# One leaf load per five blocks, queries turned beside the second tree, and a step between attention products and turned weights in a routed feed-forward kernel

## The chip, the cores and the metric

One core of a Trainium2 chip runs the whole program. The metric is the device time of one execution in microseconds; lower is better. Several executions are timed and their median is given; one more is taken with the profiler.

## The reference

64 images of 96 x 96 x 3 are cut into 36 patches each, embedded into 256 numbers, and a class token is put ahead, so that each image has 37 rows. A linear attention block (16 heads, no softmax) is added, and then a second block, which is the part the change touches: the rows are normalised and go through three "fast feed-forward" trees, one each for queries, keys and values, and a softmax attention within the image follows:

```python
for _ in range(DEPTH):                        # four levels: one of 16 leaves
    score = jnp.einsum('nd,nd->n', xf, node_w[cur]) + node_b[cur]
    cur = 2 * cur + 1 + (score >= 0).astype(jnp.int32)
leaf = cur - N_NODES
hidden = relu(xf @ w1[leaf] + b1[leaf])       # 256 -> 64
out = hidden @ w2[leaf] + b2[leaf]            # 64 -> 256
...
attn = softmax(q k^T / sqrt(256)); h = h + attn v
```

## The kernel before, in words

Three images make a tile of 112 rows; there are 22 tiles, handled in six groups of four (the last has two). The first half of the program (to about 440 us) embeds, does the linear attention, routes every row through the three trees and computes for each row a slot in a list sorted by leaf. The change does not touch it.

The second half works by tree. For each tree GpSimd scatters the 22 tiles of normalised rows into a sorted list in memory (`xs`, L506, an indirect DMA per tile). A tree's list has 35 blocks of 128 rows, each block of one leaf; the leaf of every block is an integer in `leaf_row`. Five blocks are a chunk, so a tree has 7 chunks and the three have 105 blocks in 21 chunks. SP loads chunks into `xs_sb` (three buffers, L403) and stores results `y_sb` to `ys` (two buffers, L410); a store waits until VectorE has copied the chunk's last block, and the load of the third chunk ahead stands behind it in SP's order. The third tree's weights (`load_weights(2)`, L394 and L395, some 2 MB) are issued in the same order, just before the first load of that tree.

TensorE runs one loop over steps s (L1360). In step s it turns the tokens of block s (`turn_tokens`, L1290, two transposes), multiplies block s-1 by its first weights (`up`, L1300, four matmuls), and multiplies block s-2 by its second weights (`down`, L1313, two matmuls). The leaf is only known at run time: `down` loads it from `leaf_row` into a register with `value_load` (L1309), which checks its bounds, and the register addresses the second weights. ScalarE has a loop of its own (L675): in step s it copies block s's first weights from the leaf's place to one of four buffers (`stage_weights`, L643, with a register load of its own at L640), does the ReLU of block s-1 (L651), and then the step's attention work. VectorE (L1011) evicts the turned tokens (L974) and the results (L982), and then does its attention work. Each engine works strictly in the order of its program.

After a tree's last store has landed, GpSimd gathers the results back to image order, one indirect DMA per tile (L510), into `q_got`, `k_got` and `v_got`. Queries and keys are needed turned (256 features on the partitions). `late_step` (L341) says which attention work hangs on which step: from step 80 on, each group takes four steps, queries' turn (`turn_qk`, L1327), keys' turn (the same line), products (`attend`, L1337), turn of the exponentials (`turn_probs`, L1345). Turned queries and keys are evicted by VectorE (L989) and ScalarE (L659) into a buffer `qkT` of one group, through two PSUM banks that products and turned probabilities use as well. Between products and `turn_probs` stand VectorE's scaling and maximum (L996 to L1004) and ScalarE's exponentials (L666). The first queries' turn waits for all 22 gathers of queries, each keys' turn for the gathers of its group. At the end, when the third tree's results are stored, 22 gathers of values, the products with the probabilities (L1354) and the sum with the residual close the program.

Of the kernel before, what the change touches and what calls it, by code (L numbers as in the profile page):

```python
# [11 lines left out]
GT = 4  # L12
# [17 lines left out]
CHUNK = 5  # L30
# [34 lines left out]
XS_BUFS, W_BUFS, XT_BUFS, H_BUFS, Y_BUFS = 3, 4, 3, 3, 2  # L65
# [9 lines left out]
AT_QKT = AT_Y + Y_BUFS * CHUNK * D  # L75
AT_SOFT = AT_QKT + 2 * KD * W
# [7 lines left out]
def build_program(nc, x, weights, pos, tok, ident, cols, bo, bv, mask, mask_bias, steer, prefix, node_w, thr, iota, w1, w2, out):  # L84
# [9 lines left out]
    with ExitStack() as ctx:  # L94
# [28 lines left out]
        qkT = over("qkT", AT_QKT, [128, 2, KD, W])  # L123
# [134 lines left out]
        q_in = sem("q_in")  # L258
# [90 lines left out]
        def _(sp):  # L349
# [88 lines left out]
        def _(pool):  # L438
# [80 lines left out]
            for t in range(TILES):  # L519
                gather(q_got, 0, t, q_in)  # L520
# [10 lines left out]
        def _(act):  # L531
# [102 lines left out]

            def stage_weights(i):
# [4 lines left out]
                leaf = act.value_load(leaf_row[0:1, i:i + 1], min_val=0, max_val=LEAVES - 1)  # L640
# [34 lines left out]
            for s in range(NBLOCKS + 1):  # L675
# [5 lines left out]
                if step in (0, 1):  # L681
                    key_copy(g, step)
                elif step == 2:
                    exps(g)
                elif step == 3:
                    probs_out(g)
# [3 lines left out]
        def _(dve):  # L690
# [293 lines left out]
            def query_copy(g, which):  # L984
                dve.wait_ge(qk_turned, 2 * (2 * g + which) + 1)
                if g and which == 0:
                    dve.wait_ge(att_done, g)
                n = width(g) * R
                nc.vector.tensor_copy(qkT[:, which, 0, 0:n], banks[6][:, 0:n]).then_inc(qkT0_ready, 1)  # L989
# [21 lines left out]
            for s in range(NBLOCKS + 2):  # L1011
# [5 lines left out]
                if step_of in (0, 1):  # L1017
                    query_copy(g, step_of)
                elif step_of == 2:
                    softmax_in(g)  # L1020
                elif step_of == 3:
# [16 lines left out]
        def _(pe):  # L1038
# [264 lines left out]

            def down(i):
# [4 lines left out]
                leaf = pe.value_load(leaf_row[0:1, i:i + 1], min_val=0, max_val=LEAVES - 1)  # L1309
# [6 lines left out]
            def turn_qk(g, which):  # L1316
# [149 lines left out]
```

## Time and profile before

| | us |
|---|---|
| median of 3 runs | 709.89 |
| lowest and highest run | 708.56, 711.27 |
| the profiled execution | 708.35 |
| its span, first to last instruction | 706.3 |
| TensorE matmuls busy | 589.1 (83%) |
| VectorE busy | 390.5 (55%) |
| ScalarE busy | 234.7 (33%) |
| GpSimd busy | 203.7 (29%) |

Times in the rows are counted from the start of the span. A busy share is a mean over stages that have different limits, so the stages have to be read one by one. PE is TensorE's matmuls and PEld its weight loads, DVE is VectorE, ACT ScalarE, POOL GpSimd, SP the engine that issues most DMAs; a q behind an engine's name marks its instruction queue (register loads, DMA issues). "issue" stands where an engine sat idle and nothing that the profile shows released it. Matmul starts can be relied on more than their ends, which are modelled.

### The profile page before, as it was taken

How to read it: one execution, taken by the hardware profiler on the slowest of the kernel's cores; microseconds unless marked ns; L12 is line 12 of the kernel's file. 1: busy time of each engine (PE TensorE's matmuls, PEld its weight loads, DVE VectorE, ACT ScalarE, POOL GpSimd, SP SyncE). 2: the span in 40 equal slices, each digit the busy share in tenths (PEclk: the TensorE clock that was granted, in tenths of full speed). 3: DMA queues.
4: the chain of work that ended last, by engine and by line, in shares of the span. 5: the costliest groups of instructions: out<-in, count | busy, mean ns of one | idle time of the engine just before them, and what ended most of it. 6: DMA issues, size and time to landing. Idle time of an engine off the chain costs nothing.

```text
span 706.3 us, 12406 instructions
## 1 busy us (share of the span) xinstructions
PE 589.1 (83%) x4535; PEld 526.3 (75%) x4535; DVE 390.5 (55%) x870; ACT 234.7 (33%) x524; POOL 203.7 (29%) x171
## 2 busy tenths in 40 slices
PE   4699999999999999999999986007888869777653
PEld 4699999998999899989999884006767757766532
DVE  5684667466656757485757664504555545455322
ACT  4361334133412342233323331003444434454300
POOL 2140013002300321031007410577774603700073
PEclk9899999999999999999999998558999999999867
DMA  9799002000010001000000007137897996541245
GB/s 323 254 388 389 15 1 71 10 1 1 9 72 1 1 1 40 1 2 0 2 1 1 1 7 238 60 94 243 279 273 245 281 273 220 177 154 39 75 133 152
DMA packets 56693, 79.95 MB, mean 113 GB/s; under 512 B 4249, under 2 KB 47625, under 8 KB 56057
## 3 DMA queue, kind: packets, MB, share of 16 engines
q1 hardware_dynamic: 50300, 64.02, 28.0%
q0 software_dynamic: 6336, 15.15, 6.9%
q8 instruction: 38, 0.62, 0.4%
q14 instruction: 19, 0.16, 0.1%
HBM read 41.54 MB, written 37.62 MB: 112 GB/s over the span
## 4 chain that ended last, share of the span: by engine, by line
PE 71%; DVE 7%; POOL 6%; DMA 6%; issue 5%; ACT 3%; SPq 1%; ACTq 0%; POOLq 0%; DVEq 0%
PE bank L1091 14%; PE bank L1132 8%; PE bank L1080 8%; PE bank L1049 7%; PE bank L1313 7%; PE bank L1104 7%; PE bank L1300 5%; PE bank L1120 5%; POOL xs L506 3%; PE bank L1290 3%; POOL over_v_got L510 3%; DMA over_xs<-xs 2%; PE bank L1161 1%; PE bank L1327 1%; PE bank L1337 1%
## 5 line engine op out<-in xcount | busy, mean ns | idle before, releaser
L1091 PE MATMUL bank<-sb_xT,sb_arena 128*128 128x448 f32 (+1 forms) x576 | 120.5, 355 | 3.4 <-DVE sb_v_sb L753 2.1
L561 ACT ACTIVATE sb_q_pad<-bank,sb_cols_sb 64x448 fp32r<-64x448 f32 (+1 forms) x96 | 57.5, 599 | 159.2 <-PE bank L1091 158.6
L1091 PEld LDWEIGHTS bank<-sb_xT,sb_arena 128*128 128x128 f32 x576 | 98.8, 189 | 12.8 <-issue 3.8
L763 DVE SCALAR_TENSOR_TENSOR sb_q_pad<-bank,sb_cols_sb,sb_q_pad 64x448 fp32r<-64x448 f32 (+1 forms) x96 | 61.8, 644 | 65.2 <-ACT sb_q_pad L561 64.0
L1313 PE MATMUL bank<-over_w,over_hid 65*128 x210 | 71.7, 424 | 11.2 <-issue 8.3
L982 DVE COPY over_y<-bank 128x256 f32<-128x256 f32 x105 | 44.6, 424 | 64.3 <-PE bank L1313 64.3
L1290 PE MATMUL bank<-sb_id_sb,over_xs 128*128 128x128 f32 x210 | 41.9, 283 | 43.3 <-DMA over_xs<-xs 43.3
L506 POOL DMA_INDIRECT xs<-over_xn_all,sb_x_raw x66 | 62.3, 944 | 40.8 <-DVE sb_x_raw L961 21.0
L1132 PE MATMUL bank<-sb_arena,sb_pairT 128*112 128x256 f32 x528 | 73.6, 287 | 0.0
L1132 PEld LDWEIGHTS bank<-sb_arena,sb_pairT 128*112 128x112 f32 x528 | 64.5, 175 | 6.1 <-issue 0.4
L1080 PE MATMUL bank<-sb_arena,sb_xT 128*112 128x256 f32 x528 | 67.7, 285 | 1.5 <-DVE sb_xT L746 1.4
L1290 PEld LDWEIGHTS bank<-sb_id_sb,over_xs 128*128 128x128 f32 x210 | 29.7, 148 | 52.0 <-DMA over_xs<-xs 43.8
L1080 PEld LDWEIGHTS bank<-sb_arena,sb_xT 128*112 128x112 f32 x528 | 64.6, 179 | 2.0 <-issue 1.7
L974 DVE COPY over_xsT<-bank 128x256 f32<-128x256 f32 x105 | 43.9, 418 | 39.7 <-PE bank L1290 39.7
L1300 PE MATMUL bank<-over_xsT,over_w 128*65 128x128 f32 x420 | 65.6, 280 | 0.1
L1104 PE MATMUL bank<-sb_q_pad,sb_k_high 128*112 128x224 f32 x352 | 58.3, 269 | 0.3 <-DVE sb_s_sb L781 0.3
L1049 PE MATMUL bank<-sb_arena 128*112 128x256 f32 x396 | 49.4, 287 | 8.9 <-DVE sb_arena L694 8.9
L651 ACT ACTIVATE over_hid<-bank,over_w 65x128 f32<-65x128 f32 x105 | 37.6, 358 | 56.3 <-PE bank L1300 54.7
L1049 PEld LDWEIGHTS bank<-sb_arena 128*112 128x112 f32 x396 | 48.4, 181 | 8.9 <-issue 8.9
L452 POOL TENSOR_TENSOR sb_arena<-sb_x_raw,sb_arena 128x1344 fp32r<-128x1344 f32 x9 | 29.1, 3236 | 88.4 <-ACT sb_arena L542 88.4
L1104 PEld LDWEIGHTS bank<-sb_q_pad,sb_k_high 128*112 128x112 f32 x352 | 51.4, 175 | 2.3 <-issue 0.8
L459 POOL TENSOR_TENSOR sb_xn<-sb_h_all,sb_mean 112x1024 f32<-112x1024 f32 x4 | 7.6, 1894 | 157.5 <-DVE sb_rstd L817 157.5
(108 smaller groups left out, 883.3 us busy)
## 6 DMA issues: line engine op xcount, KB each, us to landing
xs<-sb_xT SPq DMA_DIRECT2D x3, 4480.0 KB, 26.1
over_xs<-xs SPq DMA_DIRECT2D x21, 640.0 KB, 6.8
ys<-over_y SPq DMA_DIRECT2D x21, 640.0 KB, 4.2
sb_x_raw<-x SPq DMA_DIRECT2D x11, 672.0 KB, 6.2
sb_h_all<-weights SPq DMA_DIRECT2D x9, 512.0 KB, 5.9
over_w<-w SPq DMA_DIRECT2D x3, 1056.0 KB
over_w<-w SPq DMA_DIRECT2D x3, 1040.0 KB
out<-over_out SPq DMA_DIRECT2D x5, 448.0 KB, 3.7
```

The lines of the kernel that those rows point to most:

```text
L506: nc.gpsimd.indirect_dma_start(xs[tree][:, :], bass.IndirectOffsetOnAxis(ap=slots[:, tree, t:t + 1], axis=0), xn_all[0:R, t, :], None).the ...
L561: last = nc.scalar.activation(q_pad[rows, 0, j % 2, 0:nt, half, :], qk_banks(nt, j)[0][rows, 0:nt * R].rearrange("p (t r) -> p t r", r=R), ...
L763: last = nc.vector.scalar_tensor_tensor(q_pad[rows, 1, j % 2, 0:nt, half, :], qk_banks(nt, j)[0][rows, 0:nt * R].rearrange("p (t r) -> p t ...
L982: nc.vector.tensor_copy(y_sb[:, c % Y_BUFS, at, :], down_ps[i % 2][:, 0:D]).then_inc(y_ready, 1)
L1049: last = nc.tensor.matmul(embed_bank(nt, t // 2)[0:R, t % 2 * D:(t % 2 + 1) * D], arena[:, at:at + R], tok_w(k, b), start=(k == n == 0), s ...
L1080: last = nc.tensor.matmul(bank[0:R, t % 2 * D:(t % 2 + 1) * D], xT[:, a, k, t * R:(t + 1) * R], in_w(WV, k, quarter * D, D, b), start=(n = ...
L1091: last = nc.tensor.matmul(bank[:, 0:nt * R], in_w(at, k, 128 * j, 128, a), xT[:, b, k, 0:nt * R], start=(n == 0), stop=(n == 5))
L1104: last = nc.tensor.matmul(s_ps[t // 2][0:R, t % 2 * 2 * R:(t % 2 + 1) * 2 * R], (k_low if a else k_high)[:, j % 2, t * R:(t + 1) * R], q_p ...
L1132: last = nc.tensor.matmul(wo_acc[t // 2][0:R, t % 2 * D:(t % 2 + 1) * D], pairT[:, j % 2, a, t * R:(t + 1) * R], out_w(WO, j, 0, D, b), st ...
L1290: last = nc.tensor.transpose(turned_ps[i % 2][:, k * B:(k + 1) * B], xs_sb[:, c % XS_BUFS, at, k * 128:(k + 1) * 128], id_sb[:, :])
L1300: last = nc.tensor.matmul(hid_ps[i % 2][0:UP_COLS, 0:B], w_sb[:, i % W_BUFS, k * UP_COLS:(k + 1) * UP_COLS], xsT[:, i % XT_BUFS, k, :], st ...
L1313: nc.tensor.matmul(down_ps[i % 2][:, 0:D], hid[0:UP_COLS, i % H_BUFS, :], w2_sb[tree][0:UP_COLS, bass.ds(leaf * D, D)], start=True, stop=T ...
```

## The change

1. `leaves_of` loads five leaves with one instruction into five registers, at the first block of each chunk, on ScalarE and on TensorE, without the bounds check. `stage_weights` and `down` take their block's register from that list.
2. The queries have steps of their own in `late_step`: group g's turn is in step 59 + 2g, so steps 59, 61, ... 69, beside the second tree, and waits for the gathers of its own group (a semaphore for each group). The third tree's attention steps begin at 79 instead of 81: keys in step 79 + 4g, products in the next, then a step without attention work, then the turn of the probabilities.
3. Turned queries and keys are written back over `q_got` and `k_got` (the buffer `qkT` goes); one semaphore step, after both halves have been turned, releases both copies.
4. The room goes to a fourth token buffer (`XS_BUFS`), so a load is issued four chunks ahead, and `load_weights(2)` is issued after the store of chunk 10 instead of chunk 11, still just before the third tree's first load.

```diff
-XS_BUFS, W_BUFS, XT_BUFS, H_BUFS, Y_BUFS = 3, 4, 3, 3, 2
+XS_BUFS, W_BUFS, XT_BUFS, H_BUFS, Y_BUFS = 4, 4, 3, 3, 2
...
+        QUERIES, KEYS, ATTEND, PROBS = range(4)
+
         def late_step(s):
-            p = s - (TREES - 1) * BLOCKS - 10
-            return (p // 4, p % 4) if 0 <= p < 4 * GROUPS else (None, None)
+            p = s - BLOCKS - 24
+            if 0 <= p < 2 * GROUPS:
+                return (p // 2, QUERIES) if p % 2 == 0 else (None, None)
+            p = s - 2 * BLOCKS - 9
+            if 0 <= p < 4 * GROUPS and p % 4 != 2:
+                return p // 4, (KEYS, ATTEND, None, PROBS)[p % 4]
+            return None, None
+
+        def turned_over(got, tiles, k):
+            return got[:, tiles, k * R:(k + 1) * R]
+
+        def leaves_of(engine, i):
+            _, found = nc.values_load_multi_w_load_instructions(
+                leaf_row[0:1, i:i + CHUNK], engines=[engine], min_val=0, max_val=LEAVES - 1,
+                skip_runtime_bounds_check_because="a sum of sixteen comparisons, with a minimum against fifteen")
+            return found
...
-                if c + XS_BUFS == 2 * CHUNKS:
+                if c == CHUNKS + 3:
                     sp.wait_ge(scattered[2], 16 * TILES)
                     load_weights(2)
...
-                gather(q_got, 0, t, q_in)
+                gather(q_got, 0, t, q_in[t // GT])
...
-                leaf = act.value_load(leaf_row[0:1, i:i + 1], min_val=0, max_val=LEAVES - 1)
+                if i % CHUNK == 0:
+                    staged_leaf[:] = leaves_of(act.engine, i)
+                leaf = staged_leaf[i % CHUNK]
...
-            def key_copy(g, which):
-                act.wait_ge(qk_turned, 2 * (2 * g + which) + 2)
-                if g and which == 0:
-                    act.wait_ge(att_done, g)
+            def second_half(got, g, turns):
+                act.wait_ge(qk_turned, turns)
                 n = width(g) * R
-                nc.scalar.activation(qkT[:, which, 1, 0:n], banks[7][:, 0:n], ACT.Copy).then_inc(qkT1_ready, 1)
+                nc.scalar.activation(turned_over(got, tiles_of(g, 0, width(g)), 1),
+                                     banks[7][:, 0:n].rearrange("p (t r) -> p t r", r=R), ACT.Copy).then_inc(qkT1_ready, 1)
...
-                leaf = pe.value_load(leaf_row[0:1, i:i + 1], min_val=0, max_val=LEAVES - 1)
+                if i % CHUNK == 0:
+                    down_leaf[:] = leaves_of(pe.engine, i)
+                leaf = down_leaf[i % CHUNK]
                 pe.wait_ge(hid_ready, i + 1)
...
+            def turn_queries(g):
+                pe.wait_ge(q_in[g], 16 * width(g))
+                if g:
+                    pe.wait_ge(qkT0_ready, g)
+                    pe.wait_ge(qkT1_ready, g)
+                turn_rows(q_got, g)
+
+            def turn_keys(g):
+                pe.wait_ge(k_in[g], 16 * width(g))
+                if g == 0:
+                    pe.wait_ge(qkT0_ready, GROUPS)
+                    pe.wait_ge(qkT1_ready, GROUPS)
+                else:
+                    pe.wait_ge(pt_ready, g)
+                turn_rows(k_got, g)
```

`turn_rows` holds the same eight transposes as `turn_qk` did; the copies on VectorE (`first_half`) are changed in the same way as `second_half`, and `attend` reads the turned queries and keys from `q_got` and `k_got`.

## Rows read from the trace of the kernel before

**Rows 1.** Busy time by stage: stretch, its length, each engine, clock, DMA share, GB/s.

```profile
479.80:576.60 96.80, 87.85 (x552) 71.03 (x552) 51.97 (x138) 44.77 (x137) 57.31 (x62) 0.98 0.86 266
576.60:581.80 5.20, 0.00 (x0) 0.00 (x0) 0.41 (x1) 0.31 (x1) 0.00 (x0) 0.75 0.94 252
581.80:601.50 19.70, 17.38 (x104) 14.48 (x104) 9.92 (x25) 8.03 (x24) 7.77 (x9) 0.89 0.69 218
601.50:666.10 64.60, 51.90 (x382) 44.87 (x382) 33.80 (x83) 31.74 (x109) 12.75 (x14) 0.95 0.35 109
666.10:706.30 40.20, 16.09 (x44) 10.22 (x44) 10.04 (x23) 0.00 (x0) 20.51 (x22) 0.69 0.48 142
```

**Rows 2.** TensorE's timeline over the first two trees: start, length, line, operation, [idle before <- releaser].

```profile
483.26 0.80 PE L1313 MATMUL bank<-over_w,over_hid 65*128 x2
...
539.59 0.65 PE L1313 MATMUL bank<-over_w,over_hid 65*128 x2
...
540.79 0.69 PE L1313 MATMUL bank<-over_w,over_hid 65*128 x2
...
542.67 0.69 PE L1313 MATMUL bank<-over_w,over_hid 65*128 x2 [0.53 <-issue]
...
575.93 0.61 PE L1313 MATMUL bank<-over_w,over_hid 65*128 x2
...
581.84 0.69 PE L1290 MATMUL bank<-sb_id_sb,over_xs 128*128 128x128 f32 x2 [5.29 <-DMA over_xs<-xs]
...
585.30 0.97 PE L1313 MATMUL bank<-over_w,over_hid 65*128 x2
```

**Rows 3.** TensorE's timeline: the first keys' turn, and one group of four steps.

```profile
601.54 0.99 PE L1327 MATMUL bank<-sb_id_sb,over_k_got 112*128 112x112 f32 x8 [1.43 <-DMA over_k_got<-ys,sb_x_raw]
...
633.47 0.93 PE L1327 MATMUL bank<-sb_id_sb,over_q_got 112*128 112x112 f32 x8
...
634.24 0.38 PE L1290 MATMUL bank<-sb_id_sb,over_xs 128*128 128x128 f32 x2
...
635.33 0.93 PE L1327 MATMUL bank<-sb_id_sb,over_k_got 112*128 112x112 f32 x8
...
642.13 0.60 PE L1345 MATMUL bank<-sb_id_sb,over_probs 112*112 112x112 f32 x4 [2.11 <-ACT over_probs L666]
...
643.78 0.93 PE L1327 MATMUL bank<-sb_id_sb,over_q_got 112*128 112x112 f32 x8
```

**Rows 4.** The line of `down`'s register load, 490 to 576 us: count, ns min/median/max.

```profile
L1309 PEldq TENSOR_LOAD <-sb_x_raw x62: 296/308/1204, 489.7 to 575.0; - x62
L1309 PEldq FUSED_REGOPS  x62: 151/151/151, 490.1 to 575.4; - x62
```

**Rows 5.** The waits, 479.8 to 576.6 us: us in total, times, longest.

```profile
PEld bank L1313 <- issue: 16.3, 35, 1.1
...
PE bank L1313 <- issue: 6.3, 13, 0.9
```

**Rows 6.** The chain that ended last, 567 to 602 us: start, length, what.

```profile
567.36 2.11 SPq L394
...
570.01 11.78 DMA over_xs<-xs
...
595.00 6.49 DMA over_k_got<-ys,sb_x_raw
```

**Rows 7.** GpSimd's timeline, the last scatter.

```profile
527.51 0.94 POOL L506 DMA_INDIRECT xs<-over_xn_all,sb_x_raw  x1 [0.30 <-issue]
```

**Rows 8.** Busy time as in the first group, one stretch within a chunk.

```profile
541.00:545.50 4.50, 3.97 (x26) 3.24 (x26) 2.30 (x7) 2.06 (x7) 3.28 (x5) 1.00 1.04 345
```

**Rows 9.** The page's DMA issues: count, KB each, median us to landing.

```profile
ys<-over_y SPq DMA_DIRECT2D x21, 640.0 KB, 4.2
```

**Rows 10.** ScalarE's timeline in the same attention group.

```profile
641.98 0.30 ACT L643 ACTIVATE over_w<-over_w 128x132 f32 x1
```

**Rows 11.** The waits, 576.6 to 666.1 us.

```profile
PE bank L1313 <- issue: 2.0, 6, 0.6
```

More of the change, by code:

```diff
@@ L257, in build_program @@
         y_out = [sem(f"y_out{i}") for i in range(Y_BUFS)]
-        q_in = sem("q_in")
+        q_in = [sem(f"q_in{g}") for g in range(GROUPS)]
         k_in = [sem(f"k_in{g}") for g in range(GROUPS)]
@@ L632, in _ @@
             turned2(GROUPS - 1, 1)
+            staged_leaf = []
             def stage_weights(i):
@@ L680, in _ @@
                 g, step = late_step(s)
-                if step in (0, 1):
-                    key_copy(g, step)
-                elif step == 2:
+                if step == QUERIES:
+                    second_half(q_got, g, g + 1)
+                elif step == KEYS:
+                    second_half(k_got, g, GROUPS + g + 1)
+                elif step == ATTEND:
                     exps(g)
-                elif step == 3:
+                elif step == PROBS:
                     probs_out(g)
@@ L982, in y_copy, with first_half @@
                 nc.vector.tensor_copy(y_sb[:, c % Y_BUFS, at, :], down_ps[i % 2][:, 0:D]).then_inc(y_ready, 1)
[L984 to L987, printed above, removed]
+            def first_half(got, g, turns):
+                dve.wait_ge(qk_turned, turns)
                 n = width(g) * R
-                nc.vector.tensor_copy(qkT[:, which, 0, 0:n], banks[6][:, 0:n]).then_inc(qkT0_ready, 1)
+                nc.vector.tensor_copy(turned_over(got, tiles_of(g, 0, width(g)), 0),
+                                      banks[6][:, 0:n].rearrange("p (t r) -> p t r", r=R)).then_inc(qkT0_ready, 1)
             def softmax_in(g):
@@ L1302, in up @@
                 last.then_inc(up_done, 1)
+            down_leaf = []
             def down(i):
@@ L1314, in down, with turn_rows @@
                                  w2_sb[tree][0:UP_COLS, bass.ds(leaf * D, D)], start=True, stop=True).then_inc(down_done, 1)
[L1316 to L1324 removed]
+            def turn_rows(got, g):
                 for k in range(KD):
@@ L1327, in turn_qk @@
                         last = nc.tensor.transpose(banks[6 + k][:, t * R:(t + 1) * R],
-                                                   (k_got if which else q_got)[0:R, g * GT + t, k * 128:(k + 1) * 128],
-                                                   id_sb[0:R, 0:R])
-                    last.then_inc(qk_turned, 1)
+                                                   got[0:R, g * GT + t, k * 128:(k + 1) * 128], id_sb[0:R, 0:R])
+                last.then_inc(qk_turned, 1)
+            def turn_queries(g):
[12 more added lines that the diff above has]
+                turn_rows(k_got, g)
             def attend(g):
-                pe.wait_ge(qkT0_ready, 2 * g + 2)
-                pe.wait_ge(qkT1_ready, 2 * g + 2)
+                pe.wait_ge(qkT0_ready, GROUPS + g + 1)
+                pe.wait_ge(qkT1_ready, GROUPS + g + 1)
                 for t in range(width(g)):
                     for k in range(KD):
-                        last = nc.tensor.matmul(banks[6][0:R, t * R:(t + 1) * R], qkT[:, 0, k, t * R:(t + 1) * R],
-                                                qkT[:, 1, k, t * R:(t + 1) * R], start=(k == 0), stop=(k == KD - 1),
+                        last = nc.tensor.matmul(banks[6][0:R, t * R:(t + 1) * R], turned_over(q_got, g * GT + t, k),
+                                                turned_over(k_got, g * GT + t, k), start=(k == 0), stop=(k == KD - 1),
                                                 skip_group_check=True)
```

32 lines of the change are left out of this document (13 added, 19 removed).

## The prediction

> **What bounds the kernel now.** First the busy times by stage [rows 1]. From 479.8 to 666.1 us TensorE works through the 105 blocks of the three trees; the 479.8 us before it and the 40.2 us after it (last store, 22 gathers on GpSimd, last products) hold nothing that the change edits, so the time is decided in these 186 us. In the first 96.8 us TensorE is busy 87.85 us at the full clock (0.98 of 2.4 GHz), VectorE 51.97 us, ScalarE 44.77 us, and the DMA engines are at 0.86. So TensorE leads, with transfers close behind. Then 5.2 us with no TensorE work at all, and a last part of 64.6 us where it is busy 51.9 us.
>
> Next TensorE's own timeline [rows 2]. I write t_k for the start of `down(k)`: t0 = 483.26, t67 = 575.93, so 67 steps took 92.67 us, 1.383 us each. Two neighbouring steps show the two kinds: 539.59 to 540.79 is 1.20 us with no gap, 540.79 to 542.67 is 1.88 us with 0.53 us in which nothing that the trace shows is waited for ("issue"). Where `down` is not fed by a fresh register, one step is 1.09 us (634.24 to 635.33) [rows 3]: that is TensorE's floor. What is issued just there is the register load: 308 ns in the median, 1204 ns at the longest, with a bounds check of 151 ns behind it [rows 4], and only then can `down`'s weights load. The waits name the same place: 16.3 us of weight-load idle in 35 cases and 6.3 us of matmul idle in 13 [rows 5].
>
> The third reading is the hole before block 70: TensorE waits 5.29 us for `over_xs` [rows 2], and the chain of work says why: the third tree's weights issued at 567.36 (2.11 us on SP's queue), the tokens behind them at 570.01, 11.78 us to land [rows 6]. After it, 581.84 to t69 = 585.30 holds 1.6 steps of work, 1.75 us at the floor, and takes 3.46: the time is doubled, as at the lower level of the clock, 1.2 GHz, and the mean granted clock of that stage is 0.89 [rows 1, 2].
>
> The last reading is one attention group in the third tree [rows 3]: from one turn of queries to the next 10.31 us for four steps. Queries turn 633.47 to 634.24, 0.77 us; the probabilities' turn at 642.13 waits 2.11 us for the exponentials on ScalarE.
>
> **The change, part by part.**
>
> *Register loads.* On TensorE and ScalarE, 105 loads become 21 and the 105 checks (0.151 us) go. A load of five values is not in the trace. Its lower bound is one load, 0.31 us; its upper bound five, 5 x 0.308 = 1.54 us [rows 4]. I take the lower: it is one instruction, like the row. A single normal load with its check fits almost wholly beside the matmuls already queued (the gapless 1.20 us step), so four steps in five now run at the 1.09 floor, and the fifth stays at about 1.20: 1.11 on the mean by TensorE alone. ScalarE is ahead by up to four staged weights, so its own load hides there.
>
> The Trainium skill (Runtime: NRT & Kernel Launch, Instruction fetch mechanics) says that a register load costs about 200 ns per register even in bulk; by that the five would take about 1.0 us, an estimate from that page, and a part of this gain would go. The trace has single registers only, so it neither confirms nor denies it; what five trips would cost is a rival below.
>
> *Transfers at the faster pace.* Each five blocks load 640 KB and store 640 KB, 1.31 MB, and POOL adds a scatter or gather of 112 rows of 1 KB every 0.94 + 0.30 us [rows 7], 92 GB/s. Packed tightest the engines moved 345 GB/s (share 1.04) [rows 8]; over the stage 266 at 0.86, that is 309 at a full share [rows 1]. So five blocks need 1310/(345-92) = 5.2 us at best and 1310/(309-92) = 6.0 at worst: 1.04 to 1.21 us a step. Between the floors 1.09 and 1.21 I take 1.17, near the upper end because the packed rate held for 4.5 us only. 67 x (1.383 - 1.17) = **-14.3 us**. Stores have two buffers, land in 4.2 us [rows 9] and have 5.9 us: nothing there.
>
> *Third weights sooner, a fourth token buffer.* The weights and chunk 14's tokens are now both issued after the store of chunk 10 instead of 11, five blocks earlier. From the weights' issue to the tokens' landing took 14.4 us [rows 6]. From the new issue to step 70 there are 13 steps at 1.17, 15.2 us, and the query turns of steps 59 to 67, 3.8 us: 19 us. The hole goes, with some 4 us in hand, and so do the low-clock steps: t67 to t69 falls from 9.37 to 2.34, **-7.0 us**. SP's later stores stand behind the 2.1 us issue, but the next is due five blocks on. In the transfer queue the store of chunk 11 stands behind the weights; block 65's copy waits for it some 9 us after its issue. I put 0 there and keep 1.5 us for the range.
>
> *Queries turned beside the second tree.* Five turns of 0.77 us and one of half that move to steps 59 to 69, where TensorE is busy: **+4.2 us** before t69, and -3.5 us (the five that lay behind the first keys' turn) after it. They pay nothing by themselves. Their gathers can start when the last scatter is issued, 527.51 [rows 7], and tree 0's last store has landed, at t34 = 523 and some 5 us: about 529. 22 at 1.24 us are issued by 556 and landed by 562, while step 69 comes at about 565. The copies on VectorE and ScalarE (0.6 us) fit beside 1.86 us of TensorE work. The copies of both halves now start after all eight transposes; the keys' copies still have a whole step before the products.
>
> *First keys.* They are turned at step 79 instead of 81, but wait for the gathers behind tree 1's last store. That took from t69 = 585.30 to 601.54, 16.2 us [rows 2, 3]; it does not shrink with the steps. The fourth gather took 6.49 us [rows 6] behind a chunk's transfers. I take 15.2, **-1.0 us** (0 to -2.3, were it as quick as a store's 4.2 [rows 9]). TensorE arrives after 8 steps, some 10 us, so a wait of about 5 us takes the place of the 1.43 us one [rows 3], and the low clock follows it as it did at 581.84.
>
> *A step between products and turned weights.* This looks worth 2.11 us a group and is not. In ScalarE's order the exponentials stand ahead of `stage_weights` of the next step: it ran at 641.98 and ended at 642.28 [rows 10], while the turn of the probabilities began at 642.13. The inserted step needs exactly those weights in its `up`. So TensorE does one token turn (0.22 us) more and then waits at `up` for the same exponentials: 0.2 us a group, six groups, -1.2 us.
>
> From the first keys' turn to the end there are 64.6 us [rows 1]. Off: 3.5 queries, 1.2 as above, 2.0 of issue waits in this stage, gone with the loads [rows 11]. On: two steps more after the first keys, 2.2. **-4.5 us**, 60.1.
>
> Sum: -14.3 - 7.0 + 4.2 - 1.0 - 4.5 = -22.6 us. The profiled execution took 708.35 us (its span 706.3), so 685.8. The median of the runs, 709.89, lies 1.5 us above that execution; on its scale 687.3. I forecast 687.
>
> **The rivals.**
>
> 1. *Transfers become the bound.* If stores, loads and gathers pack no better than in the stage now and hold one another up, a step is 1.27: 69 x 0.10 = 6.9 us more, 694. For it: share 0.86 already. Against it: 345 GB/s in a stretch, and TensorE waits for a token chunk only at block 0 and block 70. Chance 0.2.
>
> 2. *Five registers, five trips.* Of a long load with its check, 1.20 + 0.15 us, all but the 0.53 us gap is hidden now [rows 2, 4]: 0.82. Of 1.54 us 0.72 would show in each of 21 chunks, 15 us, 702. The sentence of the Trainium skill named above (Runtime: NRT & Kernel Launch, Instruction fetch mechanics) points this way, with a smaller price. Chance 0.1.
>
> 3. *The other side: five trips under traffic.* The same load at the head of each chunk, on TensorE's sequencer, but each trip as long as the longest row, 5 x 1.204 = 6.0 us, all TensorE standing behind it: 21 x 5.2 = 108 us, about 795. It decides from a load of 1.9 us, where 21 x (1.9 - 0.82) eats the whole 22.6 us. Against it: the loads at multiples of five are issued ahead of the chunk's store. Chance 0.03.
>
> 4. *The change does not do what it says.* The 0.53 us issue gaps may not be the load's. Then a step stays at 1.383, and only the hole and the third tree gain: 687 + 14.3 = 701. Against it: the gap lies where the load is issued. Chance 0.07.
>
> The forecast has 0.6: 678 (a step at the 1.09 floor, 5.4 us; the keys' gather 1.3 us quicker; the third tree's low clock, 0.95 in the mean of 64.6 us [rows 1], worth at most 64.6 x 0.05 = 3 us, absent) to 693. The range goes to 699 to hold rival 1 whole; what is left out is rivals 2 to 4, 0.2.
>
> A measurement of this kernel can tell about 0.5%, 3.5 us, from no change. Faster 0.93: the forecast, rivals 1 and 4, and rival 2 but for a part. Same 0.04: that part, loads of nearly 1.9 us. Slower 0.03: rival 3.
>
> **What would show it.** In the changed profile: 21 register loads on each of two engines at 0.3 to 0.4 us, no checks; t67 near 565, steps of 1.09 to 1.2 without issue gaps; no wait on `over_xs` at block 70; a wait of 3 to 6 us at the first keys' turn; waits of `up` for staged weights, some 2 us in each of six groups, where the wait of the probabilities' turn was. Wrong would be: loads of over 1 us, TensorE waiting for token chunks or VectorE for a store (rival 1), queries' turns waiting for gathers, or the 2.1 us waits truly gone, which would put it near 676.

## The result, and the profile after

The changed kernel took 716.22 us (median of four runs, 715.06 to 718.55); the kernel before, beside it, 709.22 us (706.2 to 711.27). The ratio is 1.01 with a 95% interval of 1.006 to 1.014: 1% slower, where 687 us, some 3% faster, had been forecast. The profiled execution took 716.5 us, its span 714.1 us.

The busy times by stage of the changed kernel, columns as in [rows 1]; the first row is the two first trees up to the hole, the second the hole to the first keys, the third from there to the last block, the last the tail.

```profile
479.60:576.00 96.40, 84.60 (x584) 72.62 (x585) 52.86 (x137) 40.60 (x140) 57.49 (x62) 0.98 0.91 271
576.00:600.80 24.80, 16.31 (x94) 13.52 (x92) 10.50 (x27) 6.83 (x24) 6.31 (x7) 0.84 0.71 226
600.80:674.00 73.20, 57.41 (x362) 51.20 (x362) 31.55 (x82) 29.95 (x108) 14.28 (x16) 0.82 0.29 90
674.00:714.10 40.10, 20.39 (x44) 12.46 (x44) 9.91 (x23) 0.00 (x0) 20.59 (x22) 0.55 0.48 142
```

Against [rows 1] the first stage is no shorter, and the third is 73.2 us for 64.6 (its first 1.9 us are still the wait for the keys) with fewer instructions (362 matmuls against 382), more busy time (57.41 us against 51.90) and a granted clock of 0.82 against 0.95. Fewer matmuls that take longer: that is a clock, not work.

**The loads.** The line of the register load in the whole trace: count, duration in ns min/median/max, first and last start. The two last rows are TensorE's loads alone for blocks 40 and 45.

```profile
L356 ACTq TENSOR_LOAD <-sb_x_raw x21: 542/1128/2435, 446.8 to 662.2; - x21
L356 PEldq TENSOR_LOAD <-sb_x_raw x21: 587/1234/1756, 481.4 to 666.3; - x21
...
L356 PEldq TENSOR_LOAD <-sb_x_raw x1: 587/587/587, 538.3 to 538.3; - x1
...
L356 PEldq TENSOR_LOAD <-sb_x_raw x1: 1232/1232/1232, 544.2 to 544.2; - x1
```

A load of five values costs four times the single one of [rows 4], 1.23 us against 0.308, except at blocks 0, 20, 40, 60, 80 and 100, where it costs about half of that (0.54 to 0.86 us, but 1.02 and 1.76 for two of TensorE's). What it does to the steps is seen in TensorE's timeline: the start of the first `down`, one chunk, and `down(57)`.

```profile
483.05 0.96 PE L1339 MATMUL bank<-over_w,over_hid 65*128 x2
...
516.52 0.62 PE L1322 MATMUL bank<-over_xsT,over_w 128*65 128x128 f32 x4 [1.36 <-DVE over_xsT L995]
516.98 0.60 PE L1339 MATMUL bank<-over_w,over_hid 65*128 x2
...
518.60 0.69 PE L1339 MATMUL bank<-over_w,over_hid 65*128 x2 [0.36 <-issue]
...
519.78 0.60 PE L1339 MATMUL bank<-over_w,over_hid 65*128 x2
...
523.99 0.62 PE L1322 MATMUL bank<-over_xsT,over_w 128*65 128x128 f32 x4 [1.21 <-DVE over_xsT L995]
...
560.92 0.60 PE L1339 MATMUL bank<-over_w,over_hid 65*128 x2
```

Three steps of this chunk run at 1.09 to 1.18 us, as hoped; two pay for the load: 1.62 (516.98 to 518.60), TensorE's own, with a 0.36 us gap, and another with 1.2 to 1.4 us at `up`. The releaser named there, VectorE's copy, is not the true one. The row of ScalarE's own register load for block 25 and then ScalarE's timeline show it:

```profile
L356 ACTq TENSOR_LOAD <-sb_x_raw x1: 2240/2240/2240, 513.5 to 513.5; - x1
```

```profile
516.11 0.31 ACT L663 ACTIVATE over_w<-over_w 128x132 f32 x1 [2.29 <-issue]
...
523.58 0.31 ACT L663 ACTIVATE over_w<-over_w 128x132 f32 x1 [2.14 <-issue]
```

`up` starts 0.41 us after the start of each of these staged weights (516.11 to 516.52, 523.58 to 523.99), while VectorE's copy for the first was done at 515.73. Of the 2.29 us before the first, 2.24 are ScalarE's own register load: it stands ahead of the weights, and `up` needs both them and VectorE's copy. From t0 = 483.05 to 560.92, 57 steps took 77.87 us, 1.366 each. In the trace before, the same 57 steps end at:

```profile
563.37 0.69 PE L1313 MATMUL bank<-over_w,over_hid 65*128 x2 [0.57 <-issue]
```

That is 80.11 us from 483.26, 1.405 each. In these two executions the loads gave 2.2 us, not 12. In the profiles of experiments 2, 6, 7, 8 and 10 below, with the same loads, the 57 steps took 78.0 to 80.3 us, so the gain lies between nothing and 2.2 us.

**The hole has a new cause.** First SP's issues, then the chain that ended last, then VectorE's and TensorE's timelines in the changed kernel.

```profile
558.47 0.52 SPq L410 DMA_DIRECT2D over_w<-w  x1
559.03 1.02 SPq L411 DMA_DIRECT2D over_w<-w  x1
560.15 1.04 SPq L419 DMA_DIRECT2D over_xs<-xs  x1
564.98 0.37 SPq L426 DMA_DIRECT2D ys<-over_y  x1
```

```profile
564.98 14.16 DMA ys<-over_y
```

```profile
579.23 0.42 DVE L1003 COPY over_y<-bank 128x256 f32<-128x256 f32 x1 [6.18 <-DMA ys<-over_y]
```

```profile
580.57 1.11 PE L1322 MATMUL bank<-over_xsT,over_w 128*65 128x128 f32 x4 [4.07 <-DVE over_xsT L995]
581.48 1.06 PE L1339 MATMUL bank<-over_w,over_hid 65*128 x2
...
586.34 0.60 PE L1339 MATMUL bank<-over_w,over_hid 65*128 x2
```

The tokens of block 70 are no longer late. But the store of chunk 11, issued 6.5 us behind the weights' first transfer, landed after 14.16 us (the median store of the kernel before took 4.2 us [rows 9]), VectorE waited 6.18 us for its buffer, TensorE behind it 4.07 us, and the next steps ran at the lower level (`down` 1.06 us for 0.60, `up` 1.06 for 0.60). t69 came at 586.34, 103.29 us after t0, against 102.04 before [rows 2].

**The third tree.** TensorE's timeline:

```profile
602.73 1.75 PE L1346 MATMUL bank<-sb_id_sb,over_k_got 112*128 112x112 f32 x8 [5.56 <-DMA over_k_got<-ys,sb_x_raw]
...
611.72 0.62 PE L1322 MATMUL bank<-over_xsT,over_w 128*65 128x128 f32 x4 [2.14 <-DVE over_xsT L995]
613.76 1.22 PE L1339 MATMUL bank<-over_w,over_hid 65*128 x2 [1.42 <-issue]
...
617.65 1.70 PE L1346 MATMUL bank<-sb_id_sb,over_k_got 112*128 112x112 f32 x8
...
626.00 0.62 PE L1322 MATMUL bank<-over_xsT,over_w 128*65 128x128 f32 x4 [2.14 <-DVE over_xsT L995]
...
627.82 1.06 PE L1322 MATMUL bank<-over_xsT,over_w 128*65 128x128 f32 x4
...
629.53 1.43 PE L1346 MATMUL bank<-sb_id_sb,over_k_got 112*128 112x112 f32 x8
```

The 2.11 us wait of the probabilities' turn [rows 3] has become a 2.14 us wait at `up`, as foreseen, once in each of the five full groups. It comes one step later than foreseen: the inserted step runs freely (its `up` starts at 608.33, its `down` at 608.76), and the `up` that waits belongs to the step behind it. New is what follows: after four of the five waits the granted clock is at its lower level (0.50) for 3.4 to 6.8 us (`up` 1.06 us at 627.82, keys' turn 1.43 and 1.70 us for 0.93). The group shown took 11.88 us (617.65 to 629.53), where the one of [rows 3] took 10.31 with the queries' turn in it; from the first keys' turn to the sixth the mean is 11.8 us a group (to 661.59) against 11.2 before (to 657.46). ScalarE's timeline says that the wait is its order again, the last of the exponentials and then the weights:

```profile
611.23 0.19 ACT L685 ACTIVATION_READ_ACCUMULATOR over_probs<-over_soft_in,sb_neg_max 112x1 f32 x1
611.33 0.30 ACT L663 ACTIVATE over_w<-over_w 128x132 f32 x1
```

The windows view from the first keys' turn to the end of the last `down`, first of the kernel before, then of the changed one:

```profile
601.54:665.85 64.31, 51.69 (x382) 44.86 (x382) 33.80 (x82) 31.74 (x109) 12.71 (x14) 0.95 0.35 110
```

```profile
602.73:673.59 70.86, 57.19 (x362) 51.20 (x362) 31.39 (x81) 29.95 (x108) 12.96 (x14) 0.83 0.29 90
```

In sum, profiled execution against profiled execution: t0 came 0.2 us sooner; from t0 to t69 +1.25 us, to the first keys' turn +0.15, to the end of the last `down` +6.55, the tail (40.5) the same: the 7.8 us between the spans, 706.3 and 714.1.

### The profile page after: what moved, and what is told of

Same layout as the page of the kernel before. It is cut to its first block, busy times and chain, and to the rows that moved or that the text cites. A ratio compares the mean times of both kernels' runs of the same rounds, so it can differ in the third digit from the quotient of the medians.

```text
span 714.1 us, 11813 instructions
## 1 busy us (share of the span) xinstructions
PE 594.5 (83%) x4535; PEld 535.4 (75%) x4535; DVE 389.0 (54%) x870; ACT 227.0 (32%) x524; POOL 204.2 (29%) x171
## 4 chain that ended last, share of the span: by engine, by line
PE 72%; DVE 7%; POOL 6%; DMA 6%; issue 6%; ACT 2%; POOLq 0%; DVEq 0%; ACTq 0%
PE bank L1113 14%; PE bank L1102 9%; PE bank L1154 8%; PE bank L1071 7%; PE bank L1126 7%; PE bank L1322 6%; PE bank L1339 6%; PE bank L1142 5%; DMA ys<-over_y 3%; POOL xs L522 3%; PE bank L1312 3%; POOL over_v_got L526 2%; PE bank L1183 1%; PE bank L1371 1%; PE bank L1346 1%
## 5 line engine op out<-in xcount | busy, mean ns | idle before, releaser
L1322 PE MATMUL bank<-over_xsT,over_w 128*65 128x128 f32 x420 | 69.4, 292 | 22.5 <-DVE over_xsT L995 21.6
L1339 PE MATMUL bank<-over_w,over_hid 65*128 x210 | 69.2, 413 | 7.7 <-ACT over_hid L671 4.3
L1322 PEld LDWEIGHTS bank<-over_xsT,over_w 128*65 128x65 f32 x420 | 52.8, 148 | 26.6 <-DVE over_xsT L995 24.6
```

What stands on the lines that cost most here:

```text
L1322: last = nc.tensor.matmul(hid_ps[i % 2][0:UP_COLS, 0:B], w_sb[:, i % W_BUFS, k * UP_COLS:(k + 1) * UP_COLS], xsT[:, i % XT_BUFS, k, :], st ...
L1339: nc.tensor.matmul(down_ps[i % 2][:, 0:D], hid[0:UP_COLS, i % H_BUFS, :], w2_sb[tree][0:UP_COLS, bass.ds(leaf * D, D)], start=True, stop=T ...
```

## The experiments

Times are medians with lowest, highest and number of runs; ratios are to the kernel before, run beside it, with their 95% intervals. The parts of the change were undone one at a time first, then repaired, then put together.

**1. One load per block again**

```diff
-                if i % CHUNK == 0:
-                    staged_leaf[:] = leaves_of(act.engine, i)
-                leaf = staged_leaf[i % CHUNK]
+                leaf = act.value_load(leaf_row[0:1, i:i + 1], min_val=0, max_val=LEAVES - 1)
```

(and the same in `down`).

> The change with its register loads undone: one load and one bounds check per block on both engines, all else kept. Theory A (the loss is the low clock of the third tree; the five-value loads are a small gain): steps of the first two trees go from the 1.345 us that they take without the query turns back to 1.383, +2.5 us by block 66; 717 to 719 us. Theory B (a five-value load of 1.23 us is four trips and is itself the loss): 21 loads of each engine cost some 0.5 us a chunk on TensorE and up to 1.4 us on ScalarE under traffic, so taking them away gives 705 to 709 us.

716.21 us (712.79 to 719.79, 4 runs), ratio 1.013 [1.005, 1.020]: just below theory A's range and far from theory B's. Within some 5 us, by the intervals, loads of five and single loads cost the same on balance; the loss of the change lies in its other parts. Experiment 2 is the other half.

**2. The five-value loads alone, in the kernel before**

The kernel before with `leaves_of` and its two uses, and nothing else of the change.

> The kernel before with the five-value register loads alone. Theory A (the load of five values makes as many trips as one per value when it does not start at a multiple of four; what it saves in four steps it loses in the fifth and in ScalarE's order): 705 to 713, same as before. Theory B (the loads alone cost): 714 to 722. Theory C (the gain of the prediction is in them and is lost elsewhere): 690 to 699.

708.9 us (706.88 to 711.58, 12 runs), ratio 0.999 [0.997, 1.001]: theory A. The largest gain of the forecast is nil, with no other part there to take it away.

**3. Four values per load, at blocks divisible by four** (changed kernel)

```diff
-                leaf_row[0:1, i:i + CHUNK], engines=[engine], min_val=0, max_val=LEAVES - 1,
+                leaf_row[0:1, i:min(i + 4, NBLOCKS)], engines=[engine], min_val=0, max_val=LEAVES - 1,
...
-                if i % CHUNK == 0:
+                if i % 4 == 0:
+                    act.wait_ge(leaf_ready, min(i + 3, NBLOCKS - 1) // BLOCKS + 1)
                     staged_leaf[:] = leaves_of(act.engine, i)
-                leaf = staged_leaf[i % CHUNK]
+                leaf = staged_leaf[i % 4]
```

> The change with four leaves per load in place of five, at block numbers divisible by four, so that each load begins at a multiple of 16 bytes. Theory A (what costs is the place, not the number: the five-value loads at blocks 0, 20, 40, 60, 80 and 100 took 0.54 to 0.59 us where nothing disturbed them, all others 1.11 to 1.23): the 27 loads take 0.28 to 0.40 us each, the stalls of 0.5 us at each chunk's head go, the first 57 steps take 68 to 74 us in place of 77.9, and the time falls by 3 to 8 us, 708 to 713. Theory B (each value is a trip of 0.25 to 0.28 us): loads of 1.0 us, 27 of them, 715 to 718 us.

703.04 us (698.67 to 708.35, 10 runs), ratio 0.991 [0.988, 0.995]. The loads' line, then TensorE's timeline at t0 and t57:

```profile
L356 ACTq TENSOR_LOAD <-sb_x_raw x27: 291/309/1336, 447.3 to 652.9; - x27
L356 PEldq TENSOR_LOAD <-sb_x_raw x27: 311/333/1168, 481.9 to 654.5; - x27
```

```profile
483.56 1.06 PE L1339 MATMUL bank<-over_w,over_hid 65*128 x2
...
551.54 0.60 PE L1339 MATMUL bank<-over_w,over_hid 65*128 x2
```

Four values for the price of one, and 57 steps in 67.98 us, 1.193 each. This differs from the five-value load in number and in place at once, which the next run separates.

**4. The same four-value loads, one block later** (one value for block 0, then four at blocks 1, 5, 9, ...)

```diff
-                if i % 4 == 0:
+                if i == 0 or i % 4 == 1:
```

> The four-value loads moved by one block: one value for block 0, then four values at blocks 1, 5, 9 and so on, which never start at a multiple of four values. Theory A (the place decides): the loads take 0.9 to 1.3 us undisturbed, the first 57 steps near 78 us instead of 68, the whole 712 to 720. Theory B (the number decides, five are dear and four are not): loads of 0.31 us, 57 steps near 68 us, 700 to 706.

717.2 us (714.87 to 724.6, 6 runs), ratio 1.013 [1.009, 1.018].

```profile
L356 ACTq TENSOR_LOAD <-sb_x_raw x27: 479/916/2709, 446.5 to 664.6; - x27
L356 PEldq TENSOR_LOAD <-sb_x_raw x27: 697/1087/2977, 481.0 to 666.6; - x27
```

The same count of loads, of four values each but for the first, three times as long, and 14 us on the kernel: the place decides. The stage was worse than the 78 us expected: from 482.63 to 571.16, 88.53 us.

**5. Four-value loads alone, in the kernel before**

The kernel before with experiment 3's loads and nothing else of the change.

> The kernel before with loads of four leaves at blocks divisible by four, nothing else of the change. Theory A (the place of the load decides, and the steps then run at 1.19 instead of 1.38): 709.5 - 57 x 0.2 = 698, 693 to 700, part of it lost again where the third tree's tokens stand behind the weights (the wait at block 70 grows). Theory B (the gain of the four-value loads needs the earlier weights and the fourth token buffer): 704 or more.

692.14 us (690.72 to 695.18, 6 runs), ratio 0.976 [0.972, 0.979]: 18 us faster than before and 11 us faster than the changed kernel with the same loads. So the rest of the change costs 11 us by itself. And a stall does move on: in this kernel block 70 waits for its tokens longer than the 5.29 us of [rows 2], since the steps arrive sooner than the tokens.

```profile
572.44 0.69 PE L1300 MATMUL bank<-sb_id_sb,over_xs 128*128 128x128 f32 x2 [9.69 <-DMA over_xs<-xs]
```

Of the 15.6 us between the profiled spans (706.3 and 690.7), 9.5 lie between t0 and t69 and 6.0 in the third tree. There this run and experiment 3 have the same loads and differ in the rest of the change; the windows view from the first keys' turn to the last `down`, first of this run, then of experiment 3:

```profile
592.00:650.27 58.27, 46.63 (x382) 41.84 (x382) 33.45 (x82) 30.38 (x109) 12.96 (x14) 1.00 0.38 120
```

```profile
590.94:655.83 64.89, 52.65 (x362) 46.74 (x362) 31.26 (x81) 29.78 (x108) 13.06 (x14) 0.89 0.32 99
```

With no dear load in either, the rest of the change makes the stage 6.6 us longer with fewer matmuls, at a clock of 0.89 for 1.00. With five-value loads in both it is 70.86 us at 0.83 (the changed kernel) against 65.72 at 0.92 (experiment 2), with single loads 69.91 at 0.87 (experiment 1) against 64.31 at 0.95 (the kernel before). Each is one execution, but all three pairs point the same way.

**6. The third weights in six pieces, behind the stores of chunks 7 to 12** (changed kernel)

```diff
-                if c == CHUNKS + 3:
-                    sp.wait_ge(scattered[2], 16 * TILES)
-                    load_weights(2)
+                if CHUNKS <= c < CHUNKS + 6:
+                    if c == CHUNKS:
+                        sp.wait_ge(scattered[2], 16 * TILES)
+                    load_piece_of_third(c - CHUNKS)
```

Pieces 0 to 2 are thirds of the first weights' columns, 3 to 5 of the second's; the third tree waits for all six.

> The change with the third tree's weights in six pieces, one behind each store of chunks 7 to 12, in place of both whole behind chunk 10. Theory A (the store of chunk 11 lands after 14.16 us because 2 MB of weights and a chunk of tokens stand ahead of it, so VectorE waits 6.18 us and TensorE 4.07 us, and the clock falls behind that): stores land in 4 to 7 us, the wait and some 1.5 us of low clock go, 710 to 712 us. Theory B (the transfers are simply too many for this stretch, wherever they stand): another wait of 3 to 5 us appears at a later store, a token chunk or a query gather, 715 to 717 us.

711.39 us (707.92 to 715.63, 10 runs), ratio 1.003 [1.000, 1.007]: 4.8 us less than the changed kernel, as theory A had it, and the longest store took 8.3 us: that is what the store behind 2 MB of weights costs.

**7. No step between products and turned weights** (changed kernel)

```diff
-            if 0 <= p < 4 * GROUPS and p % 4 != 2:
-                return p // 4, (KEYS, ATTEND, None, PROBS)[p % 4]
+            if 0 <= p < 4 * GROUPS and p % 4 != 3:
+                return p // 4, (KEYS, ATTEND, PROBS, None)[p % 4]
```

> The change without the step between products and turned weights: keys, products, turn of the probabilities, then the step with no attention work. Theory A (the clock falls in the third tree because a group has 0.8 us less TensorE work around the same 2.1 us wait, now that the queries are turned elsewhere): mean clock of the last stage still 0.80 to 0.87, time 716 to 719 us, the 0.2 us a group being lost. Theory B (the inserted step, with its wait at the first products of a block, is what slows the stage): mean clock 0.93 or more, 707 to 711 us.

713.87 us (706.67 to 721.75, 10 runs), ratio 1.005 [1.000, 1.009], clock from the first keys to the end 0.85. The time falls between the theories, the clock on A's side: the step between is a small part of the loss, 2 to 4 us (by the medians, by the ratios) with an interval that also holds none.

**8. Idle matmuls in the step between** (changed kernel; the twelve products go into an unused part of a bank)

```diff
+            def keep_busy(n):
+                for _ in range(n):
+                    nc.tensor.matmul(banks[7][:, 448:512], id_sb[:, :], id_sb[:, 0:64], start=True, stop=True,
+                                     skip_group_check=True)
...
+                if 0 <= p < 4 * GROUPS and p % 4 == 2:
+                    keep_busy(12)
```

> The change with twelve idle matmuls (128 x 64, into unused columns of a bank, nobody reads them) at the end of the step between products and turned weights, that is in TensorE's wait. Theory A (the extra 6.6 us of the third tree are the low clock after each wait): the mean clock of the last stage rises from 0.82 to 0.93 or more, the stage shrinks by 5 to 8 us, 708 to 712 us. Theory B (the clock is a companion, the waits and the loads make the time): clock higher but time 715 to 718 us.

709.54 us (706.51 to 713.35, 10 runs), ratio 1.002 [0.999, 1.005]: theory A. Work that nobody needs made the kernel 6.7 us faster. The windows view from the first keys' turn to the last `down`:

```profile
603.72:667.70 63.98, 62.10 (x506) 58.66 (x506) 31.80 (x81) 29.51 (x108) 13.04 (x14) 0.97 0.33 100
```

The stage of the changed kernel was shown above. Here are 144 more matmul records, TensorE 97% busy, clock 0.97 for 0.83, and the stage 6.9 us shorter. ScalarE's order held TensorE up for some 2 us a group in both, here filled with idle products; what it cost beyond that was the clock.

**9. The queries' turns back in the third tree, in the old order of four steps** (changed kernel; this takes the step between away as well)

```diff
-            p = s - BLOCKS - 24
-            if 0 <= p < 2 * GROUPS:
-                return (p // 2, QUERIES) if p % 2 == 0 else (None, None)
-            p = s - 2 * BLOCKS - 9
-            if 0 <= p < 4 * GROUPS and p % 4 != 2:
-                return p // 4, (KEYS, ATTEND, None, PROBS)[p % 4]
+            p = s - 2 * BLOCKS - 10
+            if 0 <= p < 4 * GROUPS:
+                return p // 4, (QUERIES, KEYS, ATTEND, PROBS)[p % 4]
```

> The change with the queries' turns back in the third tree, in the order of before (queries, keys, products, turn of the probabilities, from step 80 on); loads, weights, buffers and the turning in place stay. Theory A (taking the queries' turns away thinned out TensorE's work around the waits, and the clock fell): mean clock of the last stage back at 0.92 to 0.95, the stage at 62 to 66 us though it holds 3.5 us more work, 708 to 712 us. Theory B (the clock fell for the five-value loads or the long wait at the first keys, not for the queries): clock 0.82 to 0.87, stage 70 to 74 us, 715 to 720 us.

710.42 us (707.49 to 718.92, 11 runs), ratio 0.999 [0.995, 1.003]. Its profiled execution was the slowest of the eleven, 718.92 us, so no clock is read from it; the same kernel was run once more:

> The changed kernel with the queries' turns back in the third tree, once more, for its clock: Theory A (the queries' turns filled TensorE's time in each group and kept the clock up): from the first keys' turn to the end a granted clock of 0.92 or more and 63 to 66 us. Theory B (the clock there falls for another reason): 0.87 or less and 69 us or more.

712.37 us (one run). The windows view from the first keys' turn to the last `down`:

```profile
603.69:669.51 65.82, 52.96 (x382) 47.48 (x382) 33.22 (x82) 30.88 (x109) 12.96 (x14) 0.90 0.30 95
```

65.82 us is what theory A said, the clock of 0.90 lies between the two. So 4 to 6 us come back with the queries' turns in each group, which fits fillers for TensorE, but one profile at 0.90 does not show that they keep the clock up. Against it as the whole cause: experiment 4, whose third tree has the changed kernel's order, reached 0.94 there and took 62.85 us. The clock in this stage is not settled by the order alone.

**10. The staged weights ahead of the exponentials on ScalarE** (changed kernel)

```diff
-                if s < NBLOCKS:
+                ahead = late_step(s - 1)[1] == ATTEND
+                if s < NBLOCKS and not ahead:
                     stage_weights(s)
-                if s >= 1:
+                if s >= 1 and not ahead:
                     relu(s - 1)
                 g, step = late_step(s)
+                if step == ATTEND:
+                    stage_weights(s + 1)
+                    relu(s)
```

> The change with one order altered: in a group's product step ScalarE copies the next block's first weights and does the ReLU of the current block before the exponentials, not behind them. Theory A (the 2.14 us wait of each group is ScalarE's order: the next products of a block need weights that stand behind the exponentials): the five full waits shrink to about 0.5 us, 8 us in sum, and with less idle time the clock stays up, 5 to 7 us more; the third-tree stage falls from 70.9 to 57 to 60 us, 702 to 706 us. Theory B (the wait is for VectorE's copy of the turned tokens, as the trace names it, which stands behind the scaling and the maximum): no change in the waits, 714 to 717 us.

702.15 us (701.12 to 705.24, 4 runs), ratio 0.989 [0.983, 0.996]: 14 us from six lines of order. The windows view over the same stage, then TensorE's timeline in one group, then ScalarE's:

```profile
602.54:658.69 56.15, 49.78 (x362) 42.83 (x362) 31.35 (x81) 29.74 (x108) 12.20 (x14) 0.95 0.36 112
```

```profile
619.84 0.65 PE L1326 MATMUL bank<-over_xsT,over_w 128*65 128x128 f32 x4 [0.60 <-DVE over_xsT L999]
...
621.14 0.60 PE L1383 MATMUL bank<-sb_id_sb,over_probs 112*112 112x112 f32 x4 [0.21 <-ACT over_probs L685]
```

```profile
617.22 0.31 ACT L663 ACTIVATE over_w<-over_w 128x132 f32 x1 [0.89 <-PE bank L1343]
618.63 0.36 ACT L671 ACTIVATE over_hid<-bank,over_w 65x128 f32<-65x128 f32 x1 [1.10 <-PE bank L1326]
619.49 0.39 ACT L685 ACTIVATE over_probs<-over_soft_in,sb_neg_max 112x112 f32<-112x112 f32 x1 [0.50 <-DVE sb_neg_max L1028]
```

The weights (617.22) are staged before the first exponential (619.49), the 2.14 us wait is 0.60, and the stage lasts 56.15 us for 70.86. Only now does the step between do what its name says: it covers the exponentials.

**11. Repairs 3, 6 and 10 together**

> The changed kernel with three repairs together: four leaves per load at blocks divisible by four, the third weights in six pieces, the staged weights and the relu ahead of the exponentials. Theory A (three separate prices: the trips of a load that does not start at a multiple of four, ScalarE's order, the store behind 2 MB of weights): the savings nearly add, 716.2 - 13.2 - 14.1 - 4.8 = 684; with some of the hole already shortened by the four-value loads, 682 to 691. First 57 steps near 68 us, the hole from t67 to t69 under 4 us, the stage from the first keys' turn to the end near 56 us. Theory B (a stall removed in one place comes back as another, such as transfers): 693 or more.

686.33 us (685.57 to 687.9, 6 runs), ratio 0.968 [0.965, 0.971]: theory A, and faster than both kernels. Its busy times by stage:

```profile
479.60:567.90 88.30, 84.49 (x591) 74.11 (x592) 54.87 (x142) 41.90 (x141) 57.62 (x62) 0.97 0.98 310
567.90:588.60 20.70, 12.31 (x89) 10.45 (x87) 8.34 (x22) 6.59 (x22) 7.71 (x9) 0.90 0.75 225
588.60:643.00 54.40, 50.36 (x362) 43.20 (x362) 31.35 (x81) 29.62 (x108) 12.79 (x14) 0.94 0.39 117
```

The hole from t67 to t69 is 5.0 us (567.85 to 572.87) and not under 4. Alone the repairs saved 13.2, 4.8 and 14.1 us, 32.1 in sum; together 29.9. In the first stage the transfers are at a share of 0.98 and 310 GB/s: there is little left for faster steps to take.

**12. The same, with the old order of four steps (queries back, no step between)**

> The same three repairs, with the queries' turns back in the third tree in the old order of four steps. Theory A (the queries' place mattered only because their turns filled time in which TensorE otherwise waited at a low clock): with the exponentials out of the way the place costs or saves only TensorE's own time: 3.5 us more behind the first keys, 4.2 less before them, so within 4 us of the run with queries beside the second tree. Theory B (the turns beside the second tree pay by themselves): 5 us or more slower than that run. Theory C (they cost by themselves): 5 us or more faster.

693.11 us (690.14 to 696.69, 6 runs), ratio 0.978 [0.974, 0.982]: 6.8 us slower than experiment 11, in theory B's range. Within the changed kernel the same edit had been 4 to 6 us faster (9). Part of the price is the step between, gone here: the probabilities' turn waits in each group again,

```profile
606.39 0.60 PE L1385 MATMUL bank<-sb_id_sb,over_probs 112*112 112x112 f32 x4 [2.12 <-ACT over_probs L691]
```

so this run does not say what the queries' place is worth by itself.

A thirteenth kernel, the kernel before with unread register loads of one to five values on SP, was to time loads by size; its trace has no register load on SP, so it measured nothing.

## Why the prediction was wrong

**Register loads: the step that failed first.** "I take the lower: it is one instruction, like the row." The load measured 1.13 (ScalarE) and 1.23 us (TensorE) in the median, nearer to the upper bound of 1.54, and the rival of five trips had the price nearly right. Its 702 was still too low, because of the second half of the same step: "ScalarE is ahead by up to four staged weights, so its own load hides there". It is not ahead: `stage_weights(s + 1)` stands behind `relu(s - 1)` in its program, so a buffer depth of four gives it less than two steps, and its load showed at `up` with 1.2 to 1.4 us, besides TensorE's own. Experiments 2 and 5 show what hangs on it: five-value loads alone are worth nothing, loads that cost 0.31 us are worth 18 us in the kernel before. One reading behind this step was wrong as well: the 1.09 us step of [rows 3] was fed by a fresh register like every other. Its load took 0.30 us from 633.64 and ran beside the queries' turn, while the load in the 1.88 us step behind 540.79 took 1.04 us. The floor of 1.09 held; a gap shows a slow load, not any load.

The Trainium skill (Runtime: NRT & Kernel Launch, Instruction fetch mechanics) gives about 200 ns a register, there for the runtime's own loads from device memory; five would take 1.0 us, an estimate from that page. The measured 1.23 us was nearer to that than to the step's 0.31; the four values at 0.31 us of experiment 3 do not follow it.

**Transfers at the faster pace** was right about the pace, which had no occasion to show in the changed kernel. 1.17 us a step was taken; 1.193 was measured once the loads were cheap, 1.366 with those of the change. Of the 12.1 us that the step gave for 57 steps (57 x 0.213), 2.2 came at most.

**Third weights sooner: a term put at 0.** The hole was to go (-7.0) and a store of chunk 11 behind the weights was named, "some 9 us", put at 0 with 1.5 in the range. It took 14.16 us and stopped VectorE for 6.18 and TensorE for 4.07, with the low clock behind; experiment 6 prices it at 4.8 us. The queries' +4.2 came on top, so that from t57 to t69 the changed kernel needs 25.4 us (103.29 - 77.87) against 21.9.

**First keys** was right in kind: a wait of 5.56 us for the forecast "about 5", the low clock behind it. The stage did not shrink (16.39 us for 15.2).

**A step between** was right: the wait moved from the probabilities' turn to `up` and stayed at 2.1 us, though at the `up` behind the inserted step and not at the inserted step's own. What failed is the stage's sum, -4.5, because it priced TensorE's work and not its clock. It took 3.5 us of turns out of groups that wait 2 us each, and counted that as time saved; the stage lost 6.5 instead. The sign of this error was within reach: the prediction named the low clock after a wait at two other places, and for this stage only as a gain. Experiment 8 shows that about 7 us of the stage is clock, experiment 10 that without the waits both go. With equal loads the rest of the change costs 5 to 7 us there (the three pairs of experiment 5), and experiment 9, which takes the queries' going and the step between back together, gives 4 to 6 us back. How the two share it, and what the moment at which a load strikes adds (1.42 us at 613.76), stays open: with the order of the changed kernel unaltered but for loads or weights, the stage was seen at clocks of 0.82 to 0.94.

Of the other rivals, the transfers did not bind. Rival 1's sign did come once, VectorE's wait for a store, but with the weights in pieces that wait was gone (experiment 6), and at a share of 0.98 a step took 1.216 us (69.29 us for 57, experiment 11) and not 1.27. In the changed kernel TensorE's loads stayed at 1.76 us or less, short of rival 3's 1.9, and the change did what it says. The side of "slower" was reached not by the mechanism named for it, but by a gain that did not come (the loads) and two costs that were left out (the store and the clock).

By stages, forecast against measured in the profiled executions: to t69 -17.1 and +1.3; to the first keys -1.0 and +0.2; to the end -4.5 and +6.5. The three repairs make true what the prediction had assumed of load, store and waits (of the waits even more), and that kernel takes 686.33 us. That it falls on the forecast of 687 is partly luck: its first two stages are longer than forecast, its third tree, 54.4 for 60.1, is shorter.

## What to carry to other kernels

An instruction that does more is not priced by the row of the small one: price it by trips until a trace shows it, and on every engine that issues it, with the lead which that engine's program order gives it and not the depth of its buffers. Where a wait names an engine that had long been done, look for another in the semaphores that `up` waits for; here it was twice ScalarE's order, and moving two calls ahead of the exponentials was worth 14 us. Work taken off an engine that then only waits can cost time: before counting it as saved, see what ends the next wait and which clock follows it.

## What was not expected of the hardware

A register load's price depends on where its values start. Least disturbed, one value took 0.28 us on ScalarE and 0.30 on TensorE, four at a block divisible by four 0.31 (0.33 on TensorE), four at one more than that 0.90 to 1.0, five at a block divisible by four 0.54 to 0.59, and five elsewhere 1.11 to 1.23; the longest of all took 2.98 (experiment 4). The exact rule is not settled by these five cases. And twelve idle matmuls a group, 144 records in all, raised the granted clock of a stage from 0.83 to 0.97 and shortened it by 6.9 us.
